# Expert tiles of a mixture-of-experts feed-forward: transposes moved from TensorE to VectorE

## The edit

The rows come from DRAM in four DMAs (one for each set of 32 partitions), each with pieces of 32 numbers, so that the 32x32 blocks stand where their transposes belong; one VectorE instruction then turns all blocks into PSUM. The activations are laid out in seven chunks of 128 columns with the short last chunk first, and sixteen VectorE block transposes move and turn them into an SBUF buffer, from which the halves are made. TensorE's eleven transposes of a tile and the DMA between the two activation buffers are gone. The buffers are still single, and waits are added accordingly: a load of rows waits for the turn of the rows before, the turn for both halves of those, the halves for the "up" that read the earlier ones, and "up" for the activations made from its banks. On ScalarE and VectorE the order of a tile's steps is changed; on the host the weights' columns are put in the matching order.

```diff
-        hA1, hA3, hB1, hB3, tA, tB, tX, yP = banks
+        hA1, hA3, hB1, hB3, xT, yP = banks[0:6]
...
         @block.tensor
-            def transpose_rows(n):
-                pe.wait_ge(row_loaded, n * 16)
-                for c in range(DC):
-                    last = nc.tensor.transpose(tX[:, c * P:(c + 1) * P].bitcast(F32R), xrow[:, c * P:(c + 1) * P],
-                                               t["identr"][:])
-                last.then_inc(xT_done, 1)
             def up(n, part, base, at):
                 f = (FA, FB)[part]
+                if not isinstance(n, int) or n:
+                    pe.wait_ge((actA, actB)[part], n)
...
-            def transpose_act(n):
-                pe.wait_ge(act_moved, n * 16)
-                for c in range(AC):
...
-                last.then_inc(aT_done, 1)
...
-            def tile(n, before=True, after=True):
+            def tile(n, before=True):
                 base, at = place(n)
                 pe.wait_ge(xT_hi, n + 1)
                 pe.wait_ge(xT_lo, n + 1)
                 up(n, 0, base, at)
-                if before:
-                    transpose_act(n)
                 up(n, 1, base, at)
-                if after:
-                    transpose_rows(n + 2)
                 if before:
                     down(n, *place(n - 1))
...
         @block.scalar
             def load_rows(n):
-                a.dma_start(xrow[:].bitcast(F32), xg_d[bass.ds(n * P, P), :]).then_inc(row_loaded, 16)
+                rows = xg_d[bass.ds(n * P, P), :].rearrange("(i b) (c j a) -> j b c i a", i=4, j=4, c=DC)
+                if not isinstance(n, int) or n:
+                    a.wait_ge(x_turned, n)
+                for j in range(4):
+                    a.dma_start(xrow[32 * j:32 * (j + 1), :].rearrange("b (c i a) -> b c i a", c=DC, i=4), rows[j])\
+                        .then_inc(row_loaded, 16)
             def hi_xT(n):
-                a.wait_ge(xT_done, n)
-                s.activation(xTh[:], tX[:].rearrange("p (c t) -> p c t", c=DC), ACT.Copy).then_inc(xT_hi, 1)
+                a.wait_ge(x_turned, n)
+                if not isinstance(n, int) or n > 1:
+                    a.wait_ge(hB_done, n - 1)
+                s.activation(xTh[:], xT[:].rearrange("p (c t) -> p c t", c=DC), ACT.Copy).then_inc(xT_hi, 1)
             def hi_aT(n):
-                a.wait_ge(aT_done, n)
-                s.activation(aTh[:, 0:3, :], tA[:, 0:3 * P].rearrange("p (c t) -> p c t", c=3), ACT.Copy)
-                s.activation(aTh[:, 3:AC, :], tB[:].rearrange("p (c t) -> p c t", c=4), ACT.Copy).then_inc(aT_hi, 1)
+                a.wait_ge(act_turned, n)
+                if not isinstance(n, int) or n > 1:
+                    a.wait_ge(y_done, n - 1)
+                s.activation(aTh[:], aT[:], ACT.Copy).then_inc(aT_hi, 1)
...
-            def move_act(n):
-                a.wait_ge(actA, n + 1)
-                a.wait_ge(actB, n + 1)
-                a.dma_start(actr[:].bitcast(F32), act[:]).then_inc(act_moved, 16)
...
             def tile(n, before=True, after=True, fetch=True):
-                gate_part(n, 0)
                 if before:
                     hi_aT(n)
+                gate_part(n, 0)
                 gate_part(n, 1)
                 if after:
                     hi_xT(n + 2)
                     if fetch:
                         load_rows(n + 2)
-                move_act(n)
                 if before:
                     store_y(n)
...
         @block.vector
+            def turn_x(n):
+                d.wait_ge(row_loaded, n * (4 * 16))
+                if not isinstance(n, int) or n > 1:
+                    d.wait_ge(xT_hi, n - 1)
+                    d.wait_ge(xT_lo, n - 1)
+                v.transpose(xT[:], xrow[:]).then_inc(x_turned, 1)
...
+            def turn_act(n):
+                d.wait_ge(actA, n + 1)
+                d.wait_ge(actB, n + 1)
+                if not isinstance(n, int) or n:
+                    d.wait_ge(aT_hi, n)
+                    d.wait_ge(aT_lo, n)
+                for i in range(4):
+                    for j in range(4):
+                        last = v.transpose(aT[32 * j:32 * (j + 1), :, 32 * i:32 * (i + 1)],
+                                           act[32 * i:32 * (i + 1), :].rearrange("p (c f) -> p c f", c=AC)
+                                           [:, :, 32 * j:32 * (j + 1)])
+                last.then_inc(act_turned, 1)
             def lo_aT(n):
                 d.wait_ge(aT_hi, n)
-                v.tensor_tensor(aTl[:, 0:3, :], tA[:, 0:3 * P].rearrange("p (c t) -> p c t", c=3),
-                                aTh[:, 0:3, :].bitcast(F32), ALU.subtract)
-                v.tensor_tensor(aTl[:, 3:6, :], tB[:, 0:3 * P].rearrange("p (c t) -> p c t", c=3),
-                                aTh[:, 3:6, :].bitcast(F32), ALU.subtract)
-                last = aTh[2 * FLAST:3 * FLAST, AC - 1, :]
-                v.tensor_tensor(last, tB[2 * FLAST:3 * FLAST, 3 * P:4 * P], last.bitcast(F32),
-                                ALU.subtract).then_inc(aT_lo, 1)
+                v.tensor_tensor(aTl[:], aT[:, 1:AC, :], aTh[:, 1:AC, :].bitcast(F32), ALU.subtract)
+                last = aTh[2 * FLAST:3 * FLAST, 0, :]
+                v.tensor_tensor(last, aT[2 * FLAST:3 * FLAST, 0, :], last.bitcast(F32), ALU.subtract).then_inc(aT_lo, 1)
             def tile(n, before=True, after=True):
-                up_part(n, 0)
                 if before:
                     lo_aT(n)
-                up_part(n, 1)
+                if after:
+                    turn_x(n + 2)
+                up_part(n, 0)
                 if after:
                     lo_xT(n + 2)
+                up_part(n, 1)
+                turn_act(n)
...
             for i in range(NPC):
                 if i == 2:
+                    turn_x(1)
                     lo_xT(1)
```

More of the change, by code:

```diff
@@ L1042, in experts_block @@
         whi, wlo = sb("whi", [P, 2 * WCOLS], F32R), sb("wlo", [P, 2 * WCOLS], F32R)
-        xrow = sb("xrow", [P, DM], F32R)
+        xrow = sb("xrow", [P, DM])
         xTh, xTl = sb("xTh", [P, DC, P], F32R), sb("xTl", [P, DC, P], F32R)
-        act, actr = sb("act", [P, AC * P]), sb("actr", [P, AC * P], F32R)
+        act = sb("act", [P, AC * P])
+        aT = sb("aT", [P, AC, P])
         aTh, aTl = sb("aTh", [P, AC, P], F32R), sb("aTl", [P, AC - 1, P], F32R)
         ysb = sb("ysb", [P, DM])
-        hA1, hA3, hB1, hB3, tA, tB, tX, yP = banks
+        hA1, hA3, hB1, hB3, xT, yP = banks[0:6]
         pool_turns, sp_turns = sem("pool_turns"), sem("sp_turns")
@@ L1055, in experts_block @@
         row_loaded = sem("row_loaded")
-        xT_done, xT_hi, xT_lo = sem("xT_done"), sem("xT_hi"), sem("xT_lo")
+        x_turned, xT_hi, xT_lo = sem("x_turned"), sem("xT_hi"), sem("xT_lo")
         hA_done, hB_done = sem("hA_done"), sem("hB_done")
         siluA, siluB, actA, actB = sem("siluA"), sem("siluB"), sem("actA"), sem("actB")
-        act_moved = sem("act_moved")
-        aT_done, aT_hi, aT_lo = sem("aT_done"), sem("aT_hi"), sem("aT_lo")
+        act_turned, aT_hi, aT_lo = sem("act_turned"), sem("aT_hi"), sem("aT_lo")
         y_done, y_copied, y_stored = sem("y_done"), sem("y_copied"), t["y_stored"]
@@ L1205, in down @@
                     w = bass.ds(at + (PIECE_AT[4] + c * DM), DM)
-                    three_passes(nc, yP[:, :], aTh[:, c, :], aTl[:, c, :], whi[:, w], wlo[:, w], c == 0, False)
-                last = mm(yP[:, :], aTh[0:3 * FLAST, AC - 1, :], whi[0:3 * FLAST, bass.ds(at + PIECE_AT[NPC - 1], DM)],
+                    three_passes(nc, yP[:, :], aTh[:, c + 1, :], aTl[:, c, :], whi[:, w], wlo[:, w], c == 0, False)
+                last = mm(yP[:, :], aTh[0:3 * FLAST, 0, :], whi[0:3 * FLAST, bass.ds(at + PIECE_AT[NPC - 1], DM)],
                           start=False, stop=True)
@@ L1221, in tile @@
                 up(n, 0, base, at)
-                if before:
-                    transpose_act(n)
                 up(n, 1, base, at)
-                if after:
-                    transpose_rows(n + 2)
                 if before:
                     down(n, *place(n - 1))
-            transpose_rows(1)
             tile(0, before=False)
             tile(1)
-            with pe.Fori(2, EXPERT_TILES - 1) as n:
+            with pe.Fori(2, EXPERT_TILES) as n:
                 tile(n)
-            tile(EXPERT_TILES - 1, after=False)
-            transpose_act(EXPERT_TILES)
             down(EXPERT_TILES, *place(EXPERT_TILES - 1))
@@ L1257, in gate_part @@
                 if not isinstance(n, int) or n:
-                    a.wait_ge(act_moved, n * 16)
-                f0, f = (0, FA)[part], (FA, FB)[part]
+                    a.wait_ge(act_turned, n)
+                f0, f = (P + FB - FLAST, P - FLAST)[part], (FA, FB)[part]
                 s.activation(act[:, f0:f0 + f], (hA1, hB1)[part][:, 0:f], ACT.Silu).then_inc((siluA, siluB)[part], 1)
-            def move_act(n):
-                a.wait_ge(actA, n + 1)
-                a.wait_ge(actB, n + 1)
```

(26 more changed lines are left out.)

## What the kernel has to compute

```python
x = L0_attn_inputs                                  # (4, 512, 512) float32
xn = _layernorm(x, axis=-1)
x = x + _L0_attn_ref(xn, ...) + _L0_ffn_ref(xn, gate_w, w1, w2, w3)

def _L0_ffn_ref(x, gate_w, w1, w2, w3):             # H, F, E, K = (512, 800, 8, 2)
    xt = x.reshape(-1, h)                           # 2048 tokens
    probs = jax.nn.softmax(xt @ gate_w.T, axis=-1)
    top_vals, top_idx = jax.lax.top_k(probs, K)
    top_vals = top_vals / jnp.sum(top_vals, axis=-1, keepdims=True)
    w_full = zeros((T, E)).at[arange(T)[:, None], top_idx].add(top_vals)
    h1 = jnp.einsum('th,efh->tef', xt, w1)
    h3 = jnp.einsum('th,efh->tef', xt, w3)
    act = jax.nn.silu(h1) * h3
    expert_out = jnp.einsum('tef,ehf->teh', act, w2)
    return jnp.einsum('te,teh->th', w_full, expert_out)
```

## The kernel as it stood

| | before |
|---|---|
| median of 3 runs | 989.27 us (988.45 to 990.86) |
| profiled execution, its own time | 989.74 us |
| its span in the trace | 988.2 us |
| mean granted TensorE clock | 0.979 of full speed |
| PE busy | 918.3 us (93%) |
| weight loads (PEld) busy | 801.5 us (81%) |
| DVE busy | 412.5 us (42%) |
| ACT busy | 324.9 us (33%) |
| POOL busy | 489.3 us (50%) |

### Its profile

One profiled execution on the slowest core, in us unless ns is written; L12 is line 12 of the kernel. 1 busy time (PEld: TensorE's weight loads), 2 busy tenths in 40 slices (PEclk: granted clock), 3 DMA queues, 4 the chain that ended last, 5 costly groups with the idle time before them and its releaser, 6 DMA issues. The chain is left out here.

```text
span 988.2 us, 17901 instructions
## 1 busy us (share of the span) xinstructions
PE 918.3 (93%) x5592; PEld 801.5 (81%) x5593; DVE 412.5 (42%) x740; ACT 324.9 (33%) x905; POOL 489.3 (50%) x347
## 2 busy tenths in 40 slices
PE   3699997899999999999999999999979899999877
PEld 2477775799999999999999989999967687777665
DVE  6834873522222222122212212222117864973893
ACT  4324662412221222122212221222125544561483
POOL 2505770570841922918419275540005874776675
PEclk9899999799999999999999999999999999999989
DMA  9303546462452632634526355332114115113311
GB/s 339 104 27 133 199 182 259 158 209 89 151 183 80 202 122 83 217 133 154 180 80 200 125 179 183 107 108 80 70 59 153 33 55 191 42 42 99 115 44 64
DMA packets 47440, 129.24 MB, mean 131 GB/s; under 512 B 5488, under 2 KB 10608, under 8 KB 47408
## 3 DMA queue, kind: packets, MB, share of 16 engines
q1 hardware_dynamic: 22128, 64.52, 19.8%
q10 hardware_dynamic: 18000, 40.44, 11.4%
q0 software_dynamic: 7280, 23.86, 7.3%
HBM read 81.03 MB, written 29.88 MB: 112 GB/s over the span
## 5 line engine op out<-in xcount | busy, mean ns | idle before, releaser
L86 PE MATMUL bank<-whi,xTh 128*128 x624 | 218.9, 351 | 3.7 <-DVE xTl L1326 3.7
L88 PE MATMUL bank<-whi,xTl 128*128 x624 | 216.5, 347 | 0.0
L87 PE MATMUL bank<-wlo,xTh 128*128 x624 | 215.0, 345 | 0.0
L1080 POOL CAST whi<-shared 128x1536 fp32r<-128x1536 f32 (+2 forms) x49 | 67.6, 1379 | 232.5 <-PE bank L1207 181.0
L1321 DVE TENSOR_TENSOR act<-act,bank 128x384 f32<-128x384 f32 x78 | 42.9, 550 | 290.8 <-ACT act L1260 290.7
L1087 POOL TENSOR_TENSOR wlo<-shared,whi 128x1536 fp32r<-128x1536 f32 (+1 forms) x42 | 151.0, 3594 | 3.4
L1260 ACT ACTIVATE act<-bank 128x384 f32<-128x384 f32 x78 | 39.3, 504 | 282.8 <-PE bank L88 278.4
L86 PEld LDWEIGHTS bank<-whi,xTh 128*128 128x128 f32 x624 | 118.5, 190 | 5.7 <-issue 4.0
L87 PEld LDWEIGHTS bank<-wlo,xTh 128*128 128x128 f32 x624 | 118.6, 190 | 2.3
L88 PEld LDWEIGHTS bank<-whi,xTl 128*128 128x128 f32 x624 | 118.2, 189 | 0.4
L86 PE MATMUL bank<-whi,aTh 128*128 x234 | 95.4, 408 | 3.2 <-DVE aTh L1336 3.2
(11 more groups left out here) (245 smaller groups left out, 1712.1 us busy)
## 6 DMA issues: line engine op xcount, KB each, us to landing
shared<-in_experts SPq DMA_DIRECT2D x28, 768.0 KB, 4.7
actr<-act ACTq DMA_DIRECT2D x39, 448.0 KB, 3.1
shared<-in_experts SPq DMA_DIRECT2D x14, 832.0 KB, 4.5
xrow<-dispatched_rows ACTq DMA_DIRECT2D x39, 256.0 KB, 2.7
expert_rows<-ysb ACTq DMA_DIRECT2D x39, 256.0 KB, 2.0
xb<-in_x SPq DMA_DIRECT2D x4, 1024.0 KB, 8.7
first_raw<-in_experts SPq DMA_DIRECT2D x4, 768.0 KB, 8.6
res<-in_x SPq DMA_DIRECT2D x12, 256.0 KB, 4.5
```

The costliest lines, as they stand in the source:

```text
L86: nc.tensor.matmul(out, hi, rhi, start=first, stop=False)
L87: nc.tensor.matmul(out, hi, rlo, start=False, stop=False)
L88: return nc.tensor.matmul(out, lo, rhi, start=False, stop=last)
L1080: return eng.activation(dst, src, ACT.Copy) if eng is nc.scalar else eng.tensor_copy(dst, src)
```

## Forecast, written ahead of the run

TensorE, busy without a gap between about 200 and 700 us, was taken to set the tile time. 989.3 - 38 (saved over 39 tiles) + 6 (first tile and longer tail) = 957 us, range 944 to 990 us.

## Measured

The kernel now needs 0.78% more time.

| | before | after |
|---|---|---|
| median | 989.52 us (987.74 to 990.86, 12 runs) | 997.70 us (991.38 to 1002.85, 12 runs) |
| ratio, 95% interval | | 1.0078 (1.0057 to 1.0099) |
| profiled execution, its own time | 989.74 us | 998.82 us |
| its span | 988.2 us | 997.3 us |
| last matmul of the first tile's "down" starts | 205.05 us | 213.34 us |

The account below looks back on a forecast made before the run.

Parts of the forecast that it names:

- The saving on TensorE: TensorE's eleven transposes per tile go: about 0.98 us less a tile, 38 us from 39 tiles, if nothing new limits.
- The loads stay hidden: Row loads must land within about 13 us of issue; forecast as hidden except at the first tile.
- The rival that was priced: Row loads of small pieces take 15 us or more; tiles 18 us, not 14; near 1,140 us; slower 0.14.
- The 6 to 9 us estimated for a load: DMA load of a tile's rows in 2,048 pieces of 128 bytes: 6 to 9 us, against 2.7 us in whole rows.
- The sum, apart from these waits: Whole kernel: 989.3 - 38 (TensorE saving) + 6 (first tile and longer tail) = 957 us.
- The chain needs about 10 us and stays hidden with some 3 us to spare.: From part B's end to the next "down": about 10 us of work, hidden behind some 13 us of other TensorE work.
- The activations' halves, put at 2.2 us whatever GpSimd does: Term of the chain before "down": making the activations' halves takes about 2.2 us, an estimate.
- Sixteen transposes at 0.3 us: VectorE's block transposes of activations, 224 columns each: about 0.3 us apiece, about 4.8 us for sixteen.

## Afterwards

### Why the prediction was wrong

**The main cause.** The change moved the transposed activations from PSUM to SBUF. The two VectorE subtractions that make their low halves thereby got both operands from SBUF, and in this trace such an instruction waits until the GpSimd instruction under way has ended. GpSimd splits the next expert's weights with instructions of 3.5 to 3.8 us in part of the tiles. There a 32-row subtraction of 0.28 us took up to 3.68 us, and TensorE's next "down" (the product with w2, which needs those halves) waited 2.6 to 2.9 us for it in seven tiles of the middle. These waits, shorter ones, and a TensorE clock at its half level (1.2 GHz) behind some of them made 37 tiles 32.6 us longer. With the transposed activations in PSUM, and nothing else changed, the kernel took 959.4 us in place of 997.7. With GpSimd's instructions cut into quarters, and VectorE's left as they were, it took 958.4 us. Either one takes back 38 to 39 us and makes the kernel 3.1% faster than the kernel before (ratio 0.9694, 0.9669 to 0.9718, for the first).

The Trainium skill's page "SBUF — State Buffer", section "SBUF: two separate sides", states the rule: VectorE and GpSimd share a port pair that is locked for a whole instruction, and a VectorE operation with two SBUF inputs takes part in that lock against a GpSimd operation that reads SBUF. The trace agrees: 3.43 us for the 0.28 us subtraction, ending 0.14 us after GpSimd's.

**What held.**
- *The saving on TensorE.* 0.98 us a tile was forecast, from gaps between starts in the timeline; undisturbed tiles went from 14.06 to 13.08 us.
- *The loads stay hidden.* The rival that was priced, rows arriving too late because of their 128-byte pieces, did not come about: in a run that loads whole rows (and leaves the exchange of blocks out) the middle tiles keep 13.08 us. The 6 to 9 us estimated for a load came to some 5: issuing the four DMAs took up to 2.8 us, and each landed 2.6 us (median) after its issue.
- *The sum, apart from these waits.* 957 us was forecast; without them the runs gave 958.4 and 959.4 us.

**The step that failed.** "The chain needs about 10 us and stays hidden with some 3 us to spare." The chain is the work from the end of part B of "up" to the start of the "down" that uses its results: gate and product, sixteen transposes, then the activations' high and low halves, 2.7 + 4.8 + 2.2 us in the forecast. Two of its terms were wrong:
- *The activations' halves, put at 2.2 us whatever GpSimd does.* Undisturbed they take 0.95 us on ScalarE and 0.96 and 0.28 us on VectorE, which is that. Beside GpSimd the two subtractions took 1.95 and 3.43 us, 4.1 us more. The forecast named no cost for operands that leave PSUM, although the change puts the turned activations into an SBUF buffer, so that both inputs of the subtractions lie in SBUF, and the page before shows GpSimd 50% busy.
- *Sixteen transposes at 0.3 us.* They take 6.65 us, 0.416 us each, not 4.8. In an undisturbed tile part B's last matmul ends at about 436.7 us (449.76 - 13.08) and the halves are done at 448.33: 11.6 us, which leaves about 1.4 us to spare in 13.08, not 3. By itself that costs nothing in the middle tiles, as the run with GpSimd's instructions in quarters shows (13.08 us in 36 of the 37); but 4.1 us of waiting less 1.4 us to spare is the 2.7 us that TensorE stood.

The 0.3 us came from the distance between the starts of two arithmetic instructions, which overlap: a 0.55 us one is followed by the next after 0.46 us. The transposes do not overlap: 0.403 us each and 0.416 us apart. The Trainium skill's page "VectorE: DVE Perf Modes", section "Two Vector instructions with no wait between them", has a model by which an instruction whose output starts in another group of 32 partitions than the last one is held until all before it have finished. Here the output's group changes with every transpose, so the trace fits it; no run tried another order.

**Where the time went, after against before** (spans 997.3 and 988.2 us): 37 tiles at 0.98 us less each give -36.3 us, and one 1.2 us delay in a tile of the kernel before, with a wait for the DMA between the activation buffers, is gone; TensorE's waits in those tiles cost +21.2 and what follows them +11.4, 9.7 of it in the four tiles in which the clock fell; the first tile's "down" ends 8.5 us later, counted from the front stage's last product, of which 6.1 us vanish when the turned activations lie in PSUM and 2.1 more with whole-row loads; the last "down" comes +2.9 us later; the back stage is 2.4 us longer, which no run explains. That makes +8.9 us, and 9.1 was measured.

### What to carry to other kernels

Before an operand is moved from PSUM to SBUF, look at which VectorE instructions then read two SBUF operands and at how long GpSimd's instructions beside them are: here each of them waited for up to nearly the length of one GpSimd instruction, the 0.28 us one for 3.4 us. Compare that with the chain's slack in the very tiles in which GpSimd works, not with an average; here 1.4 us of slack met 4.1 us. A wide spread between the shortest and the longest duration of one instruction form (0.28 to 3.68 us) is how such a wait looked here, because it is recorded as busy time, and two remedies that worked are a PSUM operand and shorter GpSimd instructions.

### What the runs showed of the hardware

- A VectorE subtraction with both operands in SBUF took 0.28 us beside an idle GpSimd and up to 3.68 us beside a GpSimd instruction of 3.5 us; with one operand in PSUM it took 0.29 us beside the same instruction. The block transposes, which read one operand from SBUF and write SBUF, took 0.40 to 0.41 us in all 624 cases, GpSimd busy or not. VectorE's wait can come twice in one chain: the first subtraction passed between two GpSimd instructions, and the second found the next one under way.
- A wait of less than 3 us on TensorE was followed in some tiles by up to 6 us at half the granted clock (1.2 GHz), and in others by none. In the four tiles of one run in which the clock fell, 11.2 us of waits became 21.0 us of lost time.
- Four DMAs with 512 pieces of 128 bytes each occupied ScalarE's queue for 2.8 us, where one DMA of 128 whole rows took 0.41 us; each of the four landed 2.6 us (median) after its issue.
